# Attention over a long context: how the row maxima get into the shifted queries

## The chip, the cores and the metric

One core of a Trainium2 chip runs the whole program. The metric is device time in microseconds, the median of several executions. The engines of the core are TensorE (PE; PEld is its weight load), VectorE (DVE), ScalarE (ACT), GpSimd (POOL) and SyncE (SP, which here only issues transfers). Each takes its instructions in its own order and waits for the others by semaphores.

## The reference, cut to what matters

The program is two layers of a model with 32 sequences of 64 positions and 256 features. The change lies in its first part, an attention from each sequence over its own context of 1601 rows of 64 features:

```python
q_r = jnp.einsum('bshq,hqr->bhsr', q_big, W_qr)
k_r = jnp.einsum('bld,hdr->bhlr', kv_r, W_kr)
scores = jnp.einsum('bhsr,bhlr->bhsl', q_r, k_r)
attn = jax.nn.softmax(scores, axis=-1)
ctx_c = jnp.einsum('bhsl,bld->bhsd', attn, kv_r)
```

There are 16 heads, so one sequence has 16 x 64 = 1024 query columns, and all heads share the 1601 rotated context rows as keys and as values. The softmax takes the largest score of each query column off before the exponential.

## The kernel before, in words

`attend` works through 32 blocks, one for each sequence. Two blocks (j = 0 and j = 1) make a pair t, and 16 pairs make the stage, which runs from about 300 to 1427 us. Weights are folded into the queries in earlier stages, so a block reads ready queries from memory.

**Operands.** Keys and queries are each split into a high and a low half in f16. `k_parts` holds the high halves of the keys on partitions 0 to 63 and the low ones on 64 to 127; `q_twice` holds the high halves of the queries on both. `k_ones` holds a row of ones on partition 0 and the high halves of the keys on 64 to 127; `q_shift` holds the negated maxima of the query columns on partition 0 and the low halves of the queries on 64 to 127. Two matmuls that add up in PSUM, `k_parts` with `q_twice` (L1035) and `k_ones` with `q_shift` (L1037), so give scores from which the maximum is already taken off.

**Two passes.** While block b's exponentials run, the maxima of block b + 1 are found. TensorE's `sequence` goes through the 13 chunks of 128 keys (the last has 65). At each chunk it makes the scores of the chunk (512 query columns at a time), some scores for the maxima of the next block (`max_scores`, L1015, 32 units from chunk 3 to chunk 11), and the values of the chunk before (`add_values`, L1048). ScalarE makes the exponentials (L944). VectorE reduces each unit to its maxima (`take_max`, L791), GpSimd and VectorE add up the exponentials of the chunks (`add_chunk`, L742 and L840; `add_both`, L847, joins the two), and in chunk 1 of the next block TensorE turns that sum into the denominators (`sum_added`, L1058), which VectorE inverts (L807) and multiplies with the values (L815). In every second block TensorE projects the finished pair (`project`, L1065) in chunk 9, and VectorE adds the result to the residual (`add_tile`, L822) and takes its statistics (`measure_tile`, L132).

**The end of a block.** VectorE joins the partial maxima (`finish_max`, L797) and negates them (L798): 128 partitions by 8 numbers, one for each of the 8 tiles of 128 query columns. In chunk 12, TensorE waits for them and turns them by a matmul with the identity (`turn_max`, L1022) into `max_turn`, 8 partitions by 128, in the PSUM bank of the sums; behind it come the values of chunks 11 and 12. ScalarE copies `max_turn` to `max_rows` in f16 (`keep_max`, L925), between the two halves of the last exponential, and SP transfers these 8 rows into the one row of `q_shift` (`load_max`, L691). The next block's first scores wait for that transfer (`max_in`). On VectorE, `finish_max` is followed by the low half of the keys two blocks on (`split_keys`, L784), then by the last running sums (`finish_adds`: L840 twice and L847).

**Order.** All orders are written out by hand, as straight code in Python functions with one hardware loop over the pairs on each engine. VectorE's loop runs over TILES - 1 = 15 pairs.

Of the kernel before, what the change touches and what calls it, by code (L numbers as in the profile page):

```python
# [23 lines left out]
P = 128  # L24
# [562 lines left out]
def attend(nc, keep, queries, w3, context):  # L587
# [45 lines left out]
    with ExitStack() as ctx:  # L633
# [13 lines left out]
        part_max, row_max = sb("part_max", [P, QTILES, 4]), sb("row_max", [P, QTILES])  # L647
        neg_max, max_rows = sb("neg_max", [P, QTILES]), sb("max_rows", [QTILES, P], F16)
        probs = [sb(f"probs{i}", [P, QCOLS]) for i in range(SLOTS)]
# [9 lines left out]
        q_cleared, k_cleared = sem("q_cleared"), sem("k_cleared")  # L659
        q_in, max_in = ([sem(f"{n}{j}") for j in range(PAIR)] for n in ("q_in", "max_in"))  # L660
        roped, copied, ones_ready = sem("roped"), sem("copied"), sem("ones_ready")
        split_hi, split_lo = sem("split_hi"), sem("split_lo")
        keys_turned, keys_hi, wide_read = sem("keys_turned"), sem("keys_hi"), sem("wide_read")
        wide_scores, neg_max_ready = sem("wide_scores"), sem("neg_max_ready")
        max_turned, max_rows_ready = sem("max_turned"), sem("max_rows_ready")
        scores_ready, probs_ready, probs_used = sem("scores_ready"), sem("probs_ready"), sem("probs_used")
# [6 lines left out]
        @block.sync  # L673
        def _(sp):
            def load_context(t, j):
                b = t * PAIR + j
                sp.wait_ge(roped, b + 1)
                context.load(sp, b, j)

            def load_queries(t, j):  # L680
                b = t * PAIR + j

                sp.wait_ge(probs_used, b * KEY_CHUNKS + KEY_CHUNKS)
                for dst, rows in ((q_twice[j][0:D_C, :], 0), (q_twice[j][D_C:P, :], 0), (q_shift[j][D_C:P, :], 1)):
                    sp.dma_start(dst, queries[rows * D_C:(rows + 1) * D_C, b, :, :].rearrange("p h s -> p (h s)")
                                 ).then_inc(q_in[j], DMA)

            def load_max(t, j):
                b = t * PAIR + j
                sp.wait_ge(max_rows_ready, b + 1)  # L690
                sp.dma_start(q_shift[j][0:1, :].rearrange("p (i q) -> p i q", i=QTILES),  # L691
                             max_rows[:]).then_inc(max_in[j], DMA)

            sp.wait_ge(q_cleared, 1)
            load_queries(0, 0)
            with sp.Fori(0, TILES - 1) as t:
                for j in range(PAIR):
                    load_context(t + 1, j)
                    load_max(t, j)
                    load_queries(t + j, 1 - j)  # L700
            load_max(TILES - 1, 0)
            load_queries(TILES - 1, 1)
            load_max(TILES - 1, 1)

# [58 lines left out]
        def _(dve):  # L763
# [8 lines left out]
            for j in range(PAIR):  # L772
                last = nc.vector.memset(k_ones[j][0:1, :], 1.0)
            last.then_inc(k_cleared, 1)
# [19 lines left out]
            def finish_max(t, j):  # L794
                b = t * PAIR + j
                dve.wait_ge(wide_read, b * UNITS + (UNITS + RING))
                order(nc.vector.tensor_reduce(row_max[:], part_max[:], AX_X, ALU.max))  # L797
                nc.vector.tensor_scalar(neg_max[:], row_max[:], -1.0, None, ALU.mult).then_inc(neg_max_ready, 1)  # L798
                dve.wait_ge(neg_max_ready, b + 1)

            def invert(t, j, q):
# [52 lines left out]
            def take_all(t, j, running, before, finished):  # L854


                if before:
                    for q in range(QUARTERS):
                        invert(*before, q)
                for piece in range(len(PIECES)):  # L860
                    for i in units_of(piece):
                        take_max(t, j, i)
                    if before and piece == DIVIDE_PIECE:
                        divide(*before)
                    if running and piece == ADD_PIECE:
                        add_chunk(*running, 0)
                if finished is not None:
                    add_tile(finished)
                finish_max(t, j)

            split_keys(0, 0)
            take_all(0, 0, None, None, None)
            split_keys(0, 1)
            take_all(0, 1, (0, 0), None, None)
            order.ended(1)
            with dve.Fori(0, TILES - 1) as t:
                order.at(t, PAIR)
                for j in range(PAIR):
                    split_keys(t + 1, j)
                    finish_adds(t, j)  # L880
                    take_all(t + 1, j, (t + j, 1 - j), (t, j), t if j == 1 else None)
                measure_tile(t)
            order.ended(TILES - 1)
            for j in range(PAIR):
# [11 lines left out]
        def _(act):  # L896
# [24 lines left out]

            def keep_max(t, j):
                b = t * PAIR + j
                act.wait_ge(max_turned, b + 1)
                nc.scalar.copy(max_rows[:], max_turn).then_inc(max_rows_ready, 1)  # L925

            def exps(t, j, c, turned):
                b = t * PAIR + j
# [11 lines left out]
                for half in range(2):  # L940
                    if half == 1 and turned:
                        keep_max(*turned)
                    act.wait_ge(scores_ready, b * EXPS + 2 * c + half + 1)
                    nc.scalar.activation(probs[slot][0:rows, half * HALF_Q:(half + 1) * HALF_Q], score[half][0:rows, :],  # L944
                                         ACT.Exp).then_inc(probs_ready, 1)
# [7 lines left out]
            def sequence(t, j, following, before, two_after):  # L953
                if before:
                    keep_values(*before)
                for c in range(KEY_CHUNKS):
                    exps(t, j, c, following if c == MAX_STEP else None)
                    if following:
# [16 lines left out]
            copy_values(0, 0)  # L975
            keep_max(0, 0)
            sequence(0, 0, (0, 1), None, (1, 0))
# [9 lines left out]
        def _(pe):  # L987
# [37 lines left out]
            def scores(t, j, c):  # L1025
                b = t * PAIR + j
                n = rows_of(c)
                if c == 0:
                    pe.wait_ge(q_in[j], t * (3 * DMA) + 3 * DMA)
                    pe.wait_ge(max_in[j], t * DMA + DMA)  # L1030
                for half in range(2):
                    if c >= 1:
                        pe.wait_ge(probs_ready, b * EXPS + 2 * c - 1 + half)
# [35 lines left out]
            def sequence(t, j, following, before, finished):  # L1069
                for c in range(KEY_CHUNKS):  # L1070
# [5 lines left out]
                    if following and c == 0:  # L1076
                        for f in fills_at(1):
                            turn_keys(*following, f)
                    if following and c == MAX_STEP:
                        if finished is not None:  # L1080
                            pe.wait_ge(tile_added, finished + 1)
                        turn_max(*following)
                    for i in pairs:
                        max_scores(*following, i)
                    if c >= 1:
                        add_values(t, j, c - 1)
                    if before and c == ADDED_STEP:
# [1824 lines left out]
```

## Time and profile before

| | us |
|---|---|
| median of 3 runs | 2686.83 (2681.96 to 2696.82) |
| profiled execution | 2687.37 |
| its span | 2685.6 |
| busy in the span: PE, DVE, ACT, POOL | 2306.9, 2087.0, 1395.4, 1505.5 |
| L791, maxima of a unit: VectorE | 516.8, 1024 times |
| L944, exponentials: ScalarE | 456.0, 832 times |
| L1048, values: TensorE | 443.1, 1664 times |

In the profile, a group is a line of the kernel on one engine with the tiles that it writes and reads, its busy time, the mean duration of one, and the idle time of the engine just before it with what ended it. Matmuls are pipelined: the next one starts before the recorded end of the one in front, so idle time in front of a matmul is counted from a modelled end.

### The profile page before, as it was taken

The page shows a single profiled execution, that of the slowest core. Times are in us where ns is not written, and L with a number is a line of the kernel's source. Part 1 is how long each engine was busy: PE and PEld are TensorE (multiplying, and loading weights), DVE is VectorE, ACT ScalarE, POOL GpSimd, SP SyncE. Part 2 cuts the span into 40 slices and gives each one's busy share as a digit, 9 for nine tenths or more (in the row PEclk, how much of TensorE's full clock was granted, in tenths as well). Part 3 has the DMA queues.
Part 4 walks back from the last instruction along what each step waited for, and adds up shares of the span by engine and source line. Part 5 has one row for each costly group of instructions (what it writes and reads, how often), then busy time and mean ns, then how long its engine had stood idle before and what let it go on. Part 6 is the DMA issues. An engine that isn't in the chain of part 4 may idle for free. (4 is left out here: it accounts for less than half of the span.)

```text
span 2685.6 us, 50876 instructions
## 1 busy us (share of the span) xinstructions
PE 2306.9 (86%) x16041; PEld 1237.0 (46%) x16041; DVE 2087.0 (78%) x3863; ACT 1395.4 (52%) x2743; POOL 1505.5 (56%) x1059
## 2 busy tenths in 40 slices
PE   7999599999999999999996786499999688688654
PEld 4444123222233232322223555499998466566443
DVE  6888677887777877777775995788887887577677
ACT  2111265555555555555552443488887565344365
POOL 1766477777777777777763442377776763000022
PEclk9999699999999999999997885699999699788887
DMA  5000000000000000000000001577886210000000
GB/s 187 1 0 0 24 25 24 19 19 22 24 24 24 24 24 24 24 24 24 18 6 0 1 0 36 214 270 266 265 262 186 64 49 22 1 0 0 1 8 24
DMA packets 57401, 149.76 MB, mean 56 GB/s; under 512 B 15024, under 2 KB 31216, under 8 KB 51056
## 3 DMA queue, kind: packets, MB, share of 16 engines
q0 software_dynamic: 14352, 88.49, 10.1%
q1 hardware_dynamic: 42976, 60.39, 7.6%
q8 instruction: 36, 0.59, 0.1%
q14 instruction: 37, 0.30, 0.0%
HBM read 119.67 MB, written 16.52 MB: 51 GB/s over the span
## 5 line engine op out<-in xcount | busy, mean ns | idle before, releaser
L944 ACT ACTIVATE xa0a_probs<-xa0a_score 128x512 f32<-128x512 f32 (+1 forms) x832 | 456.0, 597 | 412.4 <-PE xa0a_score L1037 411.6
L791 DVE TENSOR_REDUCE xa0a_part_max<-xa0a_wide 128x1 f32<-128x400 f32 (+1 forms) x1024 | 516.8, 565 | 160.0 <-PE xa0a_wide L1015 160.0
L742 POOL TENSOR_TENSOR xa0a_pool_added<-xa0a_pool_added,xa0a_probs 128x1024 f32<-128x1024 f32 x224 | 553.9, 2473 | 45.8 <-ACT xa0a_probs L944 31.8
L1048 PE MATMUL xa0a_value<-xa0a_probs,xa0a_values 128*64 128x512 f32 (+1 forms) x1664 | 443.1, 617 | 0.0
L1035 PE MATMUL xa0a_score<-xa0a_q_twice,xa0a_k_parts 128*128 128x512 f16 (+1 forms) x832 | 321.3, 386 | 10.7 <-ACT xa0a_probs L944 9.5
L1037 PE MATMUL xa0a_score<-xa0a_q_shift,xa0a_k_ones 128*128 128x512 f16 (+1 forms) x832 | 316.3, 380 | 0.0
L1035 PEld LDWEIGHTS xa0a_score<-xa0a_q_twice,xa0a_k_parts 128*128 128x128 f16 (+1 forms) x832 | 81.4, 98 | 357.6 <-ACT xa0a_probs L944 296.8
L742 POOL TENSOR_TENSOR xa0a_pool_added<-xa0a_probs 128x1024 f32<-128x1024 f32 x32 | 75.3, 2353 | 266.3 <-ACT xa0a_probs L944 266.3
L1867 PE MATMUL moep_made<-moep_x_t,moep_in_hi 128*128 128x256 f16 x1316 | 199.5, 275 | 4.4 <-issue 2.8
L1730 POOL TENSOR_TENSOR moep_hidden_lo<-moep_hidden,moep_hidden_hi 128x256 f16<-128x256 f32 x141 | 139.2, 1000 | 60.6 <-ACT moep_hidden_hi L1762 59.9
L1015 PE MATMUL xa0a_wide<-xa0a_k_parts,xa0a_q_twice 64*128 64x401 f16 (+1 forms) x512 | 142.6, 342 | 18.5 <-DVE xa0a_part_max L791 12.9
L807 DVE RECIPROCAL xa0a_sums<-xa0a_sums 128x128 f32<-128x128 f32 x128 | 108.8, 919 | 63.9 <-PE xa0a_sums L1058 63.9
L1048 PEld LDWEIGHTS xa0a_value<-xa0a_probs,xa0a_values 128*64 128x64 f32 (+1 forms) x1664 | 82.2, 134 | 140.9 <-ACT xa0a_probs L944 100.5
L234 POOL TENSOR_TENSOR ff_rstd<-ff_var_eps,keep_half_power 128x16 f32<-128x16 f32 x1 | 2.9, 2908 | 254.2 <-DVE ff_var_eps L242 254.2
L1015 PE MATMUL xa0a_wide<-xa0a_k_ones,xa0a_q_twice 64*128 64x400 f16 x512 | 142.6, 342 | 0.0
L546 ACT ACTIVATE xa_queries<-xa0m_folded 64x512 f32 x64 | 37.9, 593 | 199.4 <-PE xa0m_folded L571 199.0
L1867 PEld LDWEIGHTS moep_made<-moep_x_t,moep_in_hi 128*128 128x128 f16 x1316 | 127.5, 98 | 19.5 <-issue 3.1
L560 PE MATMUL xa0m_wide<-xa0q_x_hi,xa0q_w 128*96 (+1 forms) x512 | 132.6, 381 | 1.8 <-DVEq L507 1.8
L1794 DVE SCALAR_TENSOR_TENSOR moep_in_lo<-moe_raw,moep_in_hi 128x896 f16<-128x896 f32 x94 | 101.8, 1084 | 35.8 <-ACT moep_in_hi L1745 35.8
L1867 PE MATMUL moep_made<-moep_x_t,moep_in_lo 128*128 128x256 f16 x658 | 127.2, 275 | 0.3 <-DVE moep_in_lo L1794 0.3
L501 POOL TENSOR_TENSOR xa0m_rot<-xa0m_parts 96x512 f32<-96x512 f32 x64 | 81.3, 1270 | 72.5 <-DVE xa0m_parts L517 72.5
L1716 POOL DMA_INDIRECT moep_gathered<-token_rows,moe_token_list x94 | 90.7, 965 | 44.6 <-POOLq L71 22.4
(349 smaller groups left out, 5189.9 us busy)
## 6 DMA issues: line engine op xcount, KB each, us to landing
xa_kv<-in_ctx SPq DMA_DIRECT2D x32, 384.0 KB
lowered_rows<-moep_result SPq DMA_DIRECT2D x47, 256.0 KB, 3.1
xa0a_q_twice<-xa_queries SPq DMA_DIRECT2D x64, 128.0 KB, 2.3
xa0f_tall<-in_fold_tall SPq DMA_DIRECT2D x16, 384.0 KB, 3.0
xa0a_q_shift<-xa_queries SPq DMA_DIRECT2D x32, 128.0 KB, 2.2
keep_x<-in_x SPq DMA_DIRECT2D x4, 512.0 KB, 6.7
token_rows<-moer_rows SPq DMA_DIRECT2D x16, 128.0 KB, 1.7
keep_w_gating<-in_w_gating SPq DMA_DIRECT2D x1, 2048.0 KB, 15.1
```

What stands on the lines that cost most here:

```text
L560: last = nc.tensor.matmul(wide[h % 2][half][0:HALF, 0:SPAN], w1[:, w, c, h, half * HALF:(half + 1) * HALF], part[:, c, bass.ds(s * SPAN, S ...
L742: nc.gpsimd.tensor_tensor(pool_added[:], so_far[:], probs[(c + j) % SLOTS][:], ALU.add).then_inc(pool_adds, 1)
L791: nc.vector.tensor_reduce(part_max[:, i // 4, i % 4:i % 4 + 1], wide[(FILLS + i) % RING][:, 0:n], AX_X, ALU.max).then_inc(wide_read, 1)
L807: last = nc.vector.reciprocal(sums[:, cols], sums[:, cols])
L944: nc.scalar.activation(probs[slot][0:rows, half * HALF_Q:(half + 1) * HALF_Q], score[half][0:rows, :], ACT.Exp).then_inc(probs_ready, 1)
L1015: nc.tensor.matmul(wide[(FILLS + i + e) % RING][:, 0:hi - lo], q_twice[j][rows, i // 4 * P:(i // 4 + 1) * P], keys[j][rows, lo:hi], start= ...
L1035: nc.tensor.matmul(score[half][0:n, :], k_parts[j][:, c * P:c * P + n], q_twice[j][:, cols], start=True, stop=False)
L1037: nc.tensor.matmul(score[half][0:n, :], k_ones[j][:, c * P:c * P + n], q_shift[j][:, cols], start=False, stop=True).then_inc(scores_ready, 1)
L1048: last = nc.tensor.matmul(value[half * D_C:(half + 1) * D_C, :], values[j][0:n, c, :], probs[(c + j) % SLOTS][0:n, half * HALF_Q:(half + 1 ...
L1730: nc.gpsimd.tensor_tensor(hidden_lo[u][:, c, :], hidden[c][:], hidden_hi[u][:, c, :], ALU.subtract).then_inc(lo_ready, 1)
L1794: nc.vector.scalar_tensor_tensor(cut(in_lo[u]), cut(raw_in[r]), W_SCALE, cut(in_hi[u]), ALU.mult, ALU.subtract).then_inc(in_lo_ready, 1)
L1867: last = nc.tensor.matmul(made[c][:, part, :], w[u][:, k, 2 * c + part, :], x_t[u][:, half * CD + k, :], start=(n == 0), stop=(n == len(st ...
```

## The change

The turned maxima go to `q_shift` in another form and by another engine. Instead of one row of 1024 numbers, `q_shift` holds 8 rows on partitions 0 to 7: row i has the maxima of tile i in the columns of tile i and zeros elsewhere, and `k_ones` has 8 rows of ones to match. VectorE writes these rows (`place_max`) by two multiplications: `max_turn`, repeated over four tiles, times the identity's rows, repeated over the 128 columns of a tile. ScalarE's copy, the tile `max_rows` and SP's transfer are gone, and the scores of each half of the columns wait for that half's multiplication.

Three things are moved. On TensorE, the values of chunk 11 and the scores for maxima come ahead of `turn_max` in chunk 12. On VectorE, `add_tile` comes ahead of the last piece of reductions and no longer between these and `finish_max`; `split_keys` and `place_max` follow `finish_max`, and `measure_tile` comes behind them. VectorE's loop has 14 rounds and a last one written out behind it.

```diff
-                nc.vector.memset(k_ones[j][0:1, :], 1.0)
+                nc.vector.memset(k_ones[j][0:QTILES, :], 1.0)
...
+            def place_max(t, j):
+                b = t * PAIR + j
+                dve.wait_ge(max_turned, b + 1)
+                for half in range(2):
+                    tiles = slice(half * QTILES // 2, (half + 1) * QTILES // 2)
+                    shape = [QTILES, QTILES // 2, P]
+                    nc.vector.tensor_tensor(q_shift[j][0:QTILES, :].rearrange("p (i q) -> p i q", i=QTILES)[:, tiles, :],
+                                            max_turn.unsqueeze(1).to_broadcast(shape),
+                                            ident[0:QTILES, tiles].unsqueeze(2).to_broadcast(shape),
+                                            ALU.mult).then_inc(max_placed, 1)
...
                 for piece in range(len(PIECES)):
+                    if finished is not None and piece == len(PIECES) - 1:
+                        add_tile(finished)
                     for i in units_of(piece):
                         take_max(t, j, i)
...
-                if finished is not None:
-                    add_tile(finished)
                 finish_max(t, j)
+
+            def period(t, last):
+                finish_adds(t, 0)
+                take_all(t + 1, 0, (t, 1), (t, 0), None)
+                split_keys(t + 1, 1)
+                place_max(t + 1, 0)
+                finish_adds(t, 1)
+                take_all(t + 1, 1, (t + 1, 0), (t, 1), t)
+                if not last:
+                    split_keys(t + 2, 0)
+                place_max(t + 1, 1)
+                measure_tile(t)
...
             split_keys(0, 1)
+            place_max(0, 0)
             take_all(0, 1, (0, 0), None, None)
+            split_keys(1, 0)
+            place_max(0, 1)
             order.ended(1)
-            with dve.Fori(0, TILES - 1) as t:
+            with dve.Fori(0, TILES - 2) as t:
                 order.at(t, PAIR)
-                for j in range(PAIR):
-                    split_keys(t + 1, j)
-                    finish_adds(t, j)
-                    take_all(t + 1, j, (t + j, 1 - j), (t, j), t if j == 1 else None)
-                measure_tile(t)
-            order.ended(TILES - 1)
+                period(t, False)
+            order.ended(TILES - 2)
+            period(TILES - 2, True)
...
-            def keep_max(t, j):
-                b = t * PAIR + j
-                act.wait_ge(max_turned, b + 1)
-                nc.scalar.copy(max_rows[:], max_turn).then_inc(max_rows_ready, 1)
-
-            def exps(t, j, c, turned):
+            def exps(t, j, c):
...
                 for half in range(2):
-                    if half == 1 and turned:
-                        keep_max(*turned)
...
                 if c == 0:
                     pe.wait_ge(q_in[j], t * (3 * DMA) + 3 * DMA)
-                    pe.wait_ge(max_in[j], t * DMA + DMA)
                 for half in range(2):
+                    if c == 0:
+                        pe.wait_ge(max_placed, b * 2 + half + 1)
...
+                    for i in pairs:
+                        max_scores(*following, i)
+                    if c >= 1:
+                        add_values(t, j, c - 1)
                     if following and c == MAX_STEP:
                         if finished is not None:
                             pe.wait_ge(tile_added, finished + 1)
                         turn_max(*following)
-                    for i in pairs:
-                        max_scores(*following, i)
-                    if c >= 1:
-                        add_values(t, j, c - 1)
```

SP's `load_max`, with its three calls, and the semaphores `max_in` and `max_rows_ready` are taken out as well.

## Rows read from the trace of the kernel before

**Rows 1.** Windows: stretch, PE, PEld, DVE, ACT, POOL busy, clock, DMA.
```profile
602.00:671.00 69.00, 66.97 (x328) 20.55 (x326) 55.05 (x91) 39.00 (x70) 50.88 (x24) 1.00 0.09 23
```

**Rows 2.** Waits, 500 to 1100 us: waiting, releaser, us, times, longest.
```profile
PE xa0a_sums L1022 <- DVE xa0a_neg_max L798: 8.9, 17, 0.7
...
PE xa0a_score L1035 <- ACT xa0a_probs L944: 5.2, 18, 0.3
...
PE xa0a_wide L1015 <- DVE xa0a_part_max L791: 3.5, 9, 0.4
```

**Rows 3.** Timeline, end A: start, us, engine, line, operation, count, idle before.
```profile
599.78 0.20 DVE L798 TENSOR_SCALAR xa0a_neg_max<-xa0a_row_max 128x8 f32<-128x8 f32 x1
...
600.04 0.38 PE L1022 MATMUL xa0a_sums<-keep_ident,xa0a_neg_max 128*8 128x128 f32 x2 [0.40 <-DVE xa0a_neg_max L798]
600.10 1.02 DVE L784 TENSOR_TENSOR xa0a_split<-xa0a_rotated,xa0a_split 128x832 f16<-128x832 f32 x1
...
600.35 1.98 PE L1048 MATMUL xa0a_value<-xa0a_probs,xa0a_values 128*64 128x512 f32 x8
600.46 0.26 ACT L925 CAST xa0a_max_rows<-xa0a_sums 8x128 f16<-8x128 f32 x1 [0.63 <-PE xa0a_sums L1022]
...
601.05 2.47 DVE L840 TENSOR_TENSOR xa0a_vector_added<-xa0a_vector_added,xa0a_probs 128x1024 f32<-128x1024 f32 x2
...
602.72 0.38 PE L1035 MATMUL xa0a_score<-xa0a_q_twice,xa0a_k_parts 128*128 128x512 f16 x1
...
603.55 1.23 DVE L847 TENSOR_TENSOR xa0a_vector_added<-xa0a_vector_added,xa0a_pool_added 128x1024 f32<-128x1024 f32 x1
...
605.94 1.03 PE L1058 MATMUL xa0a_sums<-xa0a_vector_added,xa0a_ones 128*64 128x512 f32 x4
...
609.24 0.39 PE L1035 MATMUL xa0a_score<-xa0a_q_twice,xa0a_k_parts 128*128 128x512 f16 x1 [0.29 <-ACT xa0a_probs L944]
```

**Rows 4.** Timeline, end B.
```profile
635.18 0.41 DVE L822 TENSOR_TENSOR keep_x<-keep_x,xa0a_sums 128x256 f32 x1
...
635.72 0.17 DVE L798 TENSOR_SCALAR xa0a_neg_max<-xa0a_row_max 128x8 f32<-128x8 f32 x1
...
636.04 0.38 PE L1022 MATMUL xa0a_sums<-keep_ident,xa0a_neg_max 128*8 128x128 f32 x2 [0.66 <-DVE xa0a_neg_max L798]
636.18 0.43 DVE L132 BATCH_NORM_STATS2 xa0a_stats<-keep_x  x1 [0.28 <-DVE xa0a_neg_max L798]
...
636.68 1.02 DVE L784 TENSOR_TENSOR xa0a_split<-xa0a_rotated,xa0a_split 128x832 f16<-128x832 f32 x1
...
638.72 0.38 PE L1035 MATMUL xa0a_score<-xa0a_q_twice,xa0a_k_parts 128*128 128x512 f16 x1
...
640.13 1.22 DVE L847 TENSOR_TENSOR xa0a_vector_added<-xa0a_vector_added,xa0a_pool_added 128x1024 f32<-128x1024 f32 x1
...
641.93 1.03 PE L1058 MATMUL xa0a_sums<-xa0a_vector_added,xa0a_ones 128*64 128x512 f32 x4
...
642.56 2.35 POOL L742 TENSOR_TENSOR xa0a_pool_added<-xa0a_probs 128x1024 f32<-128x1024 f32 x1 [8.85 <-ACT xa0a_probs L944]
...
645.23 0.39 PE L1035 MATMUL xa0a_score<-xa0a_q_twice,xa0a_k_parts 128*128 128x512 f16 x1 [0.29 <-ACT xa0a_probs L944]
```

**Rows 5.** Timeline of TensorE ahead of the first block's scores.
```profile
329.94 0.59 PE L1035 MATMUL xa0a_score<-xa0a_q_twice,xa0a_k_parts 128*128 128x512 f16 x1 [0.67 <-DMA xa0a_q_shift<-xa0a_max_rows]
```

**Rows 6.** Timeline of VectorE, two instructions of L517.
```profile
221.67 0.68 DVE L517 TENSOR_TENSOR xa0m_parts<-xa0m_wide,xa0q_sin_q 96x512 f32<-96x512 f32 x1
222.27 0.68 DVE L517 TENSOR_TENSOR xa0m_parts<-xa0m_wide,xa0q_cos_q 96x512 f32<-96x512 f32 x1
```

**Rows 7.** VectorE's groups by form: busy us, mean ns of one, idle before.
```profile
L1216 DVE SCALAR_TENSOR_TENSOR pa_centred<-pa_sums,pa_rot 128x512 f32<-128x512 f32 x16 | 14.3, 892 | 0.6
...
L773 DVE MEMSET xa0a_k_ones<- 1x1601 f16 x2 | 2.8, 1393 | 0.7 <-DVE xa0a_k_ones L769 0.4 <-issue 0.3
...
L766 DVE MEMSET xa0a_q_shift<- 128x512 uint32 x2 | 1.0, 485 | 1.0 <-PEq L71 0.9
```

More of the change, by code:

```diff
@@ L647, in attend @@
         part_max, row_max = sb("part_max", [P, QTILES, 4]), sb("row_max", [P, QTILES])
-        neg_max, max_rows = sb("neg_max", [P, QTILES]), sb("max_rows", [QTILES, P], F16)
+        neg_max = sb("neg_max", [P, QTILES])
         probs = [sb(f"probs{i}", [P, QCOLS]) for i in range(SLOTS)]
@@ L659, in attend @@
         q_cleared, k_cleared = sem("q_cleared"), sem("k_cleared")
-        q_in, max_in = ([sem(f"{n}{j}") for j in range(PAIR)] for n in ("q_in", "max_in"))
+        q_in = [sem(f"q_in{j}") for j in range(PAIR)]
         roped, copied, ones_ready = sem("roped"), sem("copied"), sem("ones_ready")
@@ L664, in attend @@
         wide_scores, neg_max_ready = sem("wide_scores"), sem("neg_max_ready")
-        max_turned, max_rows_ready = sem("max_turned"), sem("max_rows_ready")
+        max_turned, max_placed = sem("max_turned"), sem("max_placed")
         scores_ready, probs_ready, probs_used = sem("scores_ready"), sem("probs_ready"), sem("probs_used")
@@ L686, in load_queries @@
                                  ).then_inc(q_in[j], DMA)
-            def load_max(t, j):
-                b = t * PAIR + j
-                sp.wait_ge(max_rows_ready, b + 1)
-                sp.dma_start(q_shift[j][0:1, :].rearrange("p (i q) -> p i q", i=QTILES),
-                             max_rows[:]).then_inc(max_in[j], DMA)
             sp.wait_ge(q_cleared, 1)
@@ L698, in _ @@
                     load_context(t + 1, j)
-                    load_max(t, j)
                     load_queries(t + j, 1 - j)
-            load_max(TILES - 1, 0)
             load_queries(TILES - 1, 1)
-            load_max(TILES - 1, 1)
         @block.gpsimd
@@ L772, in _ @@
             for j in range(PAIR):
-                last = nc.vector.memset(k_ones[j][0:1, :], 1.0)
+                last = nc.vector.memset(k_ones[j][0:QTILES, :], 1.0)
             last.then_inc(k_cleared, 1)
@@ L920, in copy_values @@
                 nc.scalar.copy(values[j][:], rotated[j][:]).then_inc(copied, 1)
-            def keep_max(t, j):
-                b = t * PAIR + j
-                act.wait_ge(max_turned, b + 1)
-                nc.scalar.copy(max_rows[:], max_turn).then_inc(max_rows_ready, 1)
-            def exps(t, j, c, turned):
+            def exps(t, j, c):
                 b = t * PAIR + j
@@ L956, in sequence @@
                 for c in range(KEY_CHUNKS):
-                    exps(t, j, c, following if c == MAX_STEP else None)
+                    exps(t, j, c)
                     if following:
@@ L975, in _ @@
             copy_values(0, 0)
-            keep_max(0, 0)
             sequence(0, 0, (0, 1), None, (1, 0))
```

## Prediction

> **What bounds the kernel now.** Read the windows first, one per pair of sequences, to find which engine sets the pace of the stage that is changed. In a typical one TensorE is busy for 66.97 of 69 us at a granted clock of 1.00, the higher level of 2.4 GHz, and VectorE for 55.05 [rows 1]. So TensorE's order of instructions is the bound, and only time in which TensorE stands still can be won. The waits come next: between 500 and 1100 us (some nine pairs) TensorE's matmuls wait in three places only [rows 2]. The turned maxima (L1022) wait for VectorE's negated maxima (L798), 17 times, 8.9 us; the scores of the fourth chunk wait for ScalarE, 18 times, 5.2 us; the maxima's own scores wait for VectorE, 9 times, 3.5 us. The first is what the change goes for. Last comes the timeline around two block ends, since a wait on an in-order engine is worth only what the next wait leaves of it.
>
> There are two kinds of block end, in turn. Kind A is followed by an even block [rows 3], kind B by an odd one [rows 4]; B carries the finished pair's residual add (L822) in front of the maxima and its statistics (L132) behind them. L1022 starts with an idle time of 0.40 us in front in A and 0.66 us in B. What follows it on TensorE is the same in both: the values of the last two chunks, the turning of the next keys, the first scores, and 3.2 us behind these the sums (L1058), which need VectorE's sum of all exponentials (L847). In A, L847 ends at 603.55 + 1.23 = 604.78 and L1058 starts at 605.94: VectorE is 1.16 us early. In B, 640.13 + 1.22 = 641.35 stands against 641.93: 0.58 us early. That is the whole slack behind L1022, and the change spends it twice: TensorE comes earlier, VectorE later.
>
> **What goes.** ScalarE's copy (L925) stands between the two halves of the last exponential; without it the second half comes earlier, where nothing was waiting for it that is on TensorE's path. SP's transfer goes too; TensorE waited for it for 0.67 us ahead of the first block, where no values lie in front of the scores [rows 5], and nowhere in the waits of rows 2. I count the 0.67 us once as gained. SP's query loads are still held by the same count of used exponentials, so their place does not move.
>
> **Values first.** The values of the last but one chunk move ahead of L1022. In A eight value matmuls and the turning take 602.72 - 600.35 = 2.37 us to the first scores [rows 3], one chunk's four estimated at 0.96 us. That is more than 0.40 or 0.66 us, so L1022 no longer waits, and TensorE has the first scores 0.40 us earlier in A (602.32) and 0.66 us in B (638.06). L1022 itself moves to 600.04 - 0.40 + 0.96 = 600.60 in A and 636.34 in B. ScalarE saw its result 0.42 us after its start (600.46 - 600.04), so VectorE can have it at 601.02 and 636.76.
>
> **The new work on VectorE.** Per block two multiplications of 8 partitions x 512 elements, f16 out of a PSUM operand and an SBUF operand, both repeated by a zero step. No row before has this form. The nearest is L517: 512 elements on 96 partitions, PSUM times a repeated SBUF table; one takes 0.68 us, and they start 0.60 us apart [rows 6]. Few partitions don't make it cheaper: a memset of one partition took 1.393 us for 1601 elements, 0.87 ns each, one of 128 partitions 0.485 us for 512, 0.95 ns each [rows 7]. From below I take that memset, 2 x 0.485 = 0.97 us; from above the dearest repeated operand at this size, L1216, 2 x 0.892 = 1.78 us. I take 2 x 0.60 = 1.20 us, the row of the nearest form. Eight rows of ones instead of one cost nothing, by the same memset rows.
>
> They stand behind the split of the next keys (L784) and ahead of the running sums (L840, L847). In A the split leaves VectorE at 601.05, just behind 601.02, so nothing is lost by waiting: the sums start at 602.25, L847 ends at 605.98, and L1058 can start at about 606.03 (0.05 us as between L798's end, 599.98, and L1022). TensorE alone would be there at 605.54. So L1058 waits 0.49 us and starts 0.09 us *later* than before. One thing is given back: the fourth chunk's scores waited 0.29 us for ScalarE [rows 3], whose chain begins with the first scores and so ends 0.40 us earlier; TensorE now gets there at 606.03 + (609.24 - 0.29 - 605.94) = 609.04, against 609.24. Net of A: -0.20 us.
>
> In B the residual add leaves the path of the maxima, to a place ahead of the last reductions, where VectorE stood idle; so L784 is done by about 636.7 and the multiplications start at 636.76, when the turned maxima arrive. With 1.20 us they end at 637.96. The statistics, now behind them, take 636.68 - 636.18 = 0.50 us, and I add 0.16 us for their wait (0.28 us idle in front of them, against 0.12 us from L798 to L784 in A): 638.62. Sums and L847 then take what they took, 641.35 - (636.68 + 0.95) = 3.72 us: 642.34, and L1058 starts at about 642.40, 0.47 us later than before, after a wait of 1.13 us (641.27 without it). The fourth chunk's scores: 642.40 + (645.23 - 0.29 - 641.93) = 645.41 against 645.23. Net of B: +0.18 us.
>
> What queues behind: while VectorE waits for the turned maxima, the running sums stand behind it, and L1058 waits for these. GpSimd's first sum of the next block waits for L847 too, but for the second exponential anyway, 642.56 [rows 4], later than 642.34. The first scores wait for the two multiplications: done at about 601.73 and 602.33 in A against scores at 602.32 and 0.43 us behind, so not late; and lateness there would only take the place of the wait at L1058.
>
> **Sum.** 16 ends of kind A x -0.20 = -3.2; 15 of kind B x +0.18 = +2.7; the start -0.67; together -1.2 us. The profiled execution took 2687.37 us (span 2685.6), 0.54 us above the median of the runs, so 2686.2 by the profile; I say 2686. Each 0.1 us that I am wrong in the multiplications moves it by 31 x 0.1 = 3.1 us: with 0.97 us 2679, with 1.78 us 2704.
>
> One rule would make it worse. Two instructions of L517 start 0.60 us apart where one lasts 0.68 us [rows 6]. The Trainium skill ("VectorE: DVE Perf Modes", The DRAIN you can't avoid) says that the next instruction starts only once the pipe of the one before is empty. The trace disagrees for this form; by the rule each end of a block would pay the full 0.68 us twice, and the sum would be 2691 instead of 2686 (rival 3).
>
> **Rivals.**
> 1. The gain arrives whole: TensorE is earlier by 0.40 and 0.66 us and L1058 does not wait. 16 x 0.40 + 15 x 0.66 + 0.67 = 17.0 us, 2670. For it: L1022's wait is the largest of its kind [rows 2]. Against it: the multiplications would have to fit into 0.71 us in A and 0.07 us in B. 7%.
> 2. Slower: the multiplications cost what the dearest repeated operand costs, 1.78 us, all of it in front of L1058: 2704. It is slower than before from 1.24 us on, and by over 0.5% from some 1.66 us. For it: a zero step on the innermost element, which L517 doesn't have. Against it: the cost at L517 is the usual one for 512 elements. 8%.
> 3. No overlap between VectorE's instructions: 2 x 0.68 us, 0.16 us more at 31 ends, 2691. 17%.
> 4. The change doesn't do what it says: the values in front wait for ScalarE instead, and the same time is lost at L1022: 2687. Against it: the values of that chunk follow the scores behind it without a wait now. 5%.
>
> **Numbers.** The forecast has the remaining 63%. The range leaves out most of rivals 1 and 2: 2677 to 2699. Half a per cent, 13 us, is about what a measurement of this kernel can tell from no change: faster by more needs rival 1, 0.08; slower by more needs rival 2, 0.08; within, 0.84.
>
> **What would show it.** Right: L1022 without idle time in front; two multiplications of some 0.68 us, 0.60 us apart; L1058 waiting for L847, about 0.5 us in A and 1.1 us in B; the wait for ScalarE at the fourth chunk's scores gone; TensorE's busy share unchanged. Wrong: no wait at L1058 (rival 1), multiplications above 0.8 us (rival 2), or a wait of the first scores for them that L1058 doesn't absorb.

## The result and the profile after

The changed kernel took 2674.89 us (10 runs, 2668.99 to 2685.95) against 2687.18 us for the kernel before (10 runs, 2681.96 to 2696.82): a ratio of 0.9953 with an interval of 0.994 to 0.9965, so 12.3 us less. That is just within the half per cent that the forecast named, with an interval that reaches beyond it, and 2.1 us below the range: the forecast of 2686 us was wrong. Single runs lie up to 17 us apart, more than the whole effect. So I also read the **stage length** in each profile, from the first block's turned maxima to the last projection. The first fence has these two rows of the kernel before, the second the same two of the changed one (timeline of TensorE: start, us, engine, line, operation, count, idle before).

```profile
327.11 0.60 PE L1022 MATMUL xa0a_sums<-keep_ident,xa0a_neg_max 128*8 128x128 f32 x2 [1.83 <-DVE xa0a_neg_max L798]
...
1429.96 5.10 PE L1065 MATMUL xa0a_sums<-xa_w,xa0a_mixed 128*128 128x256 f32 x16 [4.29 <-DVE xa0a_mixed L815]
```

```profile
329.31 0.59 PE L1028 MATMUL xa0a_sums<-keep_ident,xa0a_neg_max 128*8 128x128 f32 x2 [1.83 <-DVE xa0a_neg_max L789]
...
1420.96 5.22 PE L1072 MATMUL xa0a_sums<-xa_w,xa0a_mixed 128*128 128x256 f32 x16 [4.29 <-DVE xa0a_mixed L817]
```

1429.96 - 327.11 = 1102.85 us became 1420.96 - 329.31 = 1091.65: 11.20 us less, out of 12.7 by which the profiled span is shorter (2685.6 to 2672.9). A second profile of the changed kernel gave 1091.62, so this length, repeated to 0.03 us in this one pair of profiles, tells effects that the medians can't. It is "the stage" below. The profiled execution took 2674.70 us.

The page of the changed kernel (busy time of each engine, share, count), and its window of one pair (as [rows 1]):

```profile
PE 2312.9 (87%) x16041; PEld 1236.6 (46%) x16041; DVE 2117.2 (79%) x3927; ACT 1387.9 (52%) x2711; POOL 1506.0 (56%) x1059
```

```profile
602.00:671.00 69.00, 67.95 (x335) 20.89 (x334) 57.49 (x96) 39.45 (x71) 50.90 (x24) 1.00 0.10 26
```

VectorE has 30.2 us more work (2117.2 - 2087.0) and the program is shorter all the same, since TensorE, busy for 67.95 of 69 us instead of 66.97, sets the pace. The waits of TensorE's matmuls between 500 and 1100 us (as [rows 2]):

```profile
PE xa0a_sums L1065 <- DVE xa0a_vector_added L849: 7.9, 18, 0.6
...
PE xa0a_wide L1021 <- DVE xa0a_part_max L782: 1.5, 9, 0.2
```

The wait for the turned maxima (8.9 us) and that for ScalarE at the fourth chunk (5.2) are gone, one for the denominators has come (7.9), and the maxima's own scores wait 1.5 us instead of 3.5. Lines have moved: L1058 of the kernel before is L1065 now, L1022 is L1028, L1015 L1021, L1048 L1055, L784 L775, L791 L782, L847 L849, and the running sums L840 are L842. The negation L798 is L789, and L798 now names the new multiplications. End A and end B of the changed kernel (as [rows 3] and [rows 4]):

```profile
596.33 2.02 DVE L782 TENSOR_REDUCE xa0a_part_max<-xa0a_wide 128x1 f32<-128x401 f32 x4 [0.74 <-PE xa0a_wide L1021]
...
599.40 0.39 PE L1028 MATMUL xa0a_sums<-keep_ident,xa0a_neg_max 128*8 128x128 f32 x2
...
599.88 1.27 DVE L798 TENSOR_TENSOR xa0a_q_shift<-xa0a_sums,keep_ident 8x512 f16<-8x512 f32 x2
...
601.08 2.46 DVE L842 TENSOR_TENSOR xa0a_vector_added<-xa0a_vector_added,xa0a_probs 128x1024 f32<-128x1024 f32 x2
...
601.18 0.38 PE L1042 MATMUL xa0a_score<-xa0a_q_twice,xa0a_k_parts 128*128 128x512 f16 x1
...
603.49 1.08 PE L1055 MATMUL xa0a_value<-xa0a_probs,xa0a_values 128*64 128x512 f32 x4
...
604.85 1.08 PE L1065 MATMUL xa0a_sums<-xa0a_vector_added,xa0a_ones 128*64 128x512 f32 x4 [0.28 <-DVE xa0a_vector_added L849]
```

```profile
631.80 2.02 DVE L782 TENSOR_REDUCE xa0a_part_max<-xa0a_wide 128x1 f32<-128x401 f32 x4
...
635.34 1.27 DVE L798 TENSOR_TENSOR xa0a_q_shift<-xa0a_sums,keep_ident 8x512 f16<-8x512 f32 x2
...
636.53 0.40 DVE L132 BATCH_NORM_STATS2 xa0a_stats<-keep_x  x1
...
636.65 0.38 PE L1042 MATMUL xa0a_score<-xa0a_q_twice,xa0a_k_parts 128*128 128x512 f16 x1
...
636.87 2.45 DVE L842 TENSOR_TENSOR xa0a_vector_added<-xa0a_vector_added,xa0a_probs 128x1024 f32<-128x1024 f32 x2
...
638.95 1.08 PE L1055 MATMUL xa0a_value<-xa0a_probs,xa0a_values 128*64 128x512 f32 x4
...
639.35 1.23 DVE L849 TENSOR_TENSOR xa0a_vector_added<-xa0a_vector_added,xa0a_pool_added 128x1024 f32<-128x1024 f32 x1
...
640.63 1.08 PE L1065 MATMUL xa0a_sums<-xa0a_vector_added,xa0a_ones 128*64 128x512 f32 x4 [0.60 <-DVE xa0a_vector_added L849]
640.65 2.36 POOL L733 TENSOR_TENSOR xa0a_pool_added<-xa0a_probs 128x1024 f32<-128x1024 f32 x1 [8.39 <-DVE xa0a_vector_added L849]
...
664.36 2.02 DVE L782 TENSOR_REDUCE xa0a_part_max<-xa0a_wide 128x1 f32<-128x401 f32 x4 [0.74 <-PE xa0a_wide L1021]
```

Two multiplications take 1.27 us and the sums begin 1.20 us behind the first. To put the same place of both kernels beside each other, I count from the last reductions of each end. In the kernel before these are the first two rows, and the third is where the next ones stand:

```profile
597.50 2.02 DVE L791 TENSOR_REDUCE xa0a_part_max<-xa0a_wide 128x1 f32<-128x401 f32 x4 [0.77 <-PE xa0a_wide L1015]
...
633.25 2.02 DVE L791 TENSOR_REDUCE xa0a_part_max<-xa0a_wide 128x1 f32<-128x401 f32 x4 [0.41 <-PE xa0a_wide L1015]
...
666.25 2.02 DVE L791 TENSOR_REDUCE xa0a_part_max<-xa0a_wide 128x1 f32<-128x401 f32 x4 [0.77 <-PE xa0a_wide L1015]
```

From the reductions to the denominators, and from there to the next reductions, in us:

| | before | after | difference | predicted |
|---|---|---|---|---|
| A, to the denominators | 605.94 - 597.50 = 8.44 | 604.85 - 596.33 = 8.52 | +0.08 | +0.09 |
| A, from there on | 27.31 | 26.95 | -0.36 | -0.29 |
| B, to the denominators | 641.93 - 633.25 = 8.68 | 640.63 - 631.80 = 8.83 | +0.15 | +0.47 |
| B, from there on | 24.32 | 23.73 | -0.59 | -0.29 |

A pair is 0.72 us shorter, 15 pairs 10.8 us; the start gives 0.87 (first scores behind the first turning: 329.94 - 327.11 = 2.83 us before, by [rows 5], and 331.27 - 329.31 = 1.96 after).

### The profile page after: what moved, and what is told of

It reads as the page before. It is cut to its first block and busy times, and to the rows that moved or that the text cites. A ratio compares the mean times of both kernels' runs of the same rounds, so it can differ in the third digit from the quotient of the medians.

```text
span 2672.9 us, 50782 instructions
## 1 busy us (share of the span) xinstructions
PE 2312.9 (87%) x16041; PEld 1236.6 (46%) x16041; DVE 2117.2 (79%) x3927; ACT 1387.9 (52%) x2711; POOL 1506.0 (56%) x1059
## 5 line engine op out<-in xcount | busy, mean ns | idle before, releaser
L782 DVE TENSOR_REDUCE xa0a_part_max<-xa0a_wide 128x1 f32<-128x400 f32 (+1 forms) x1024 | 515.5, 565 | 146.1 <-PE xa0a_wide L1021 144.9
L1055 PE MATMUL xa0a_value<-xa0a_probs,xa0a_values 128*64 128x512 f32 (+1 forms) x1664 | 448.6, 618 | 0.0
L1021 PE MATMUL xa0a_wide<-xa0a_k_parts,xa0a_q_twice 64*128 64x401 f16 (+1 forms) x512 | 142.6, 342 | 15.2 <-DVE xa0a_part_max L782 9.5
L1055 PEld LDWEIGHTS xa0a_value<-xa0a_probs,xa0a_values 128*64 128x64 f32 (+1 forms) x1664 | 82.2, 134 | 131.7 <-ACT xa0a_probs L951 79.2
L1021 PE MATMUL xa0a_wide<-xa0a_k_ones,xa0a_q_twice 64*128 64x400 f16 x512 | 142.6, 342 | 0.0
```

The source lines that it names most:

```text
L782: nc.vector.tensor_reduce(part_max[:, i // 4, i % 4:i % 4 + 1], wide[(FILLS + i) % RING][:, 0:n], AX_X, ALU.max).then_inc(wide_read, 1)
L1021: nc.tensor.matmul(wide[(FILLS + i + e) % RING][:, 0:hi - lo], q_twice[j][rows, i // 4 * P:(i // 4 + 1) * P], keys[j][rows, lo:hi], start= ...
L1055: last = nc.tensor.matmul(value[half * D_C:(half + 1) * D_C, :], values[j][0:n, c, :], probs[(c + j) % SLOTS][0:n, half * HALF_Q:(half + 1 ...
```

## The experiments

My theory: the gain over the forecast lies in B, where the statistics cost less than 0.66 us, and in the middle of the block, where GpSimd sets the length of one of VectorE's sums. The rivals: values first alone bring it, or the eight rows alone.

**e1: the rows, without values first.** The changed kernel with TensorE's old order; the moves on VectorE stay.

```diff
+                    if following and c == MAX_STEP:
...
+                        turn_max(*following)
...
                         add_values(t, j, c - 1)
-                    if following and c == MAX_STEP:
...
-                        turn_max(*following)
```

> The changed kernel with one part undone: on TensorE the turning of the maxima stands again ahead of the values of chunk 11. Theory (the sum of the exponentials on VectorE, which the denominators wait for, sets the end of a block; the turning is early enough either way): the wait comes back to the turning, 0.4 to 0.5 us, and goes from the denominators (0.28 us in A to nearly none, 0.60 us in B to about 0.2 us). What is lost is only that ScalarE's chain begins later: 0.28 us in A, 0.07 us in B, together some 5 us, a ratio to the kernel before of about 0.997. Rival (the order on TensorE is the gain): 0.40 us in A and 0.55 us in B are lost, some 15 us, ratio 1.001.

2680.26 us, ratio 0.9966 (0.9951 to 0.9981); the stage is 6.3 us longer than in the changed kernel. Its waits:

```profile
PE xa0a_sums L1028 <- DVE xa0a_neg_max L789: 7.3, 17, 0.5
...
PE xa0a_wide L1021 <- DVE xa0a_part_max L782: 3.3, 9, 0.4
...
PE xa0a_sums L1065 <- DVE xa0a_vector_added L849: 1.9, 9, 0.2
```

The turned maxima are waited for again, and the denominators hardly. The rival that values first is worth 15 us by itself falls. The maxima's own scores wait 3.3 us again instead of 1.5. Two rows of an end B, the last reductions and GpSimd's first sum, show why:

```profile
633.57 2.02 DVE L782 TENSOR_REDUCE xa0a_part_max<-xa0a_wide 128x1 f32<-128x401 f32 x4
...
642.64 2.36 POOL L733 TENSOR_TENSOR xa0a_pool_added<-xa0a_probs 128x1024 f32<-128x1024 f32 x1 [8.59 <-ACT xa0a_probs L951]
```

With later scores it is ScalarE's exponential that releases GpSimd again, 642.64 - 633.57 = 9.07 us behind the reductions instead of 640.65 - 631.80 = 8.85. The denominators of B stand where they stood, 8.83 us behind them, so it is behind these that B loses.

**e4: values first alone, in the kernel before.** The same lines of TensorE moved the other way, with copy and transfer kept.

```diff
-                    if following and c == MAX_STEP:
...
-                        turn_max(*following)
...
                         add_values(t, j, c - 1)
+                    if following and c == MAX_STEP:
...
+                        turn_max(*following)
```

> The kernel before with one part of the change alone: the values of chunk 11 ahead of the turning; copy and transfer of the maxima as before. Theory (the transfer, 2.6 us from the turning to the first scores, then lands too late): the wait at the turning goes, the first scores wait for the transfer, 0.43 us later than before in A and 0.17 us in B, so 16 x 0.43 + 15 x 0.17 = 9 us slower than the kernel before, ratio 1.0035. Rival (values first is worth its 0.40 and 0.66 us by itself): 16 us faster, ratio 0.994.

2699.93 us, ratio 1.0043 (1.0028 to 1.0058); stage 12.9 us longer than in the kernel before. Slower as I expected, but by another way than the transfer. The end of a block in this kernel:

```profile
603.87 0.39 PE L1022 MATMUL xa0a_sums<-keep_ident,xa0a_neg_max 128*8 128x128 f32 x2
...
604.29 0.26 ACT L925 CAST xa0a_max_rows<-xa0a_sums 8x128 f16<-8x128 f32 x1 [1.16 <-PE xa0a_sums L1022]
...
605.09 0.65 PE L1048 MATMUL xa0a_value<-xa0a_probs,xa0a_values 65*64 65x512 f32 x2 [0.83 <-ACT xa0a_probs L944]
```

ScalarE's copy stands in front of the second half of the last exponential and waits 1.16 us for a turning that now comes later; the values of that chunk then wait 0.83 us, 15.0 us in 18 waits between 500 and 1100 us. So the parts don't add up: the change without values first (e1) gives -4.9 us in the stage (1097.94 against 1102.85), the order alone +12.9, both together -11.2. That the copy's place comes free, which the prediction counted as nothing, is what makes values first possible; this is read from these waits, and no run keeps the copy beside the eight rows.

**e2: statistics ahead of the multiplications.**

```diff
+                measure_tile(t)
                 if not last:
                     split_keys(t + 2, 0)
                 place_max(t + 1, 1)
-                measure_tile(t)
```

> The changed kernel with the residual's statistics again right behind the maxima, ahead of the split of the keys and the eight rows. Theory (these statistics cost VectorE's chain 0.34 us where they now stand and 0.64 us more idle and busy time where they stood, so that moving them pays for a part of the new rows): in ends of kind B the denominators wait 0.3 us more, some 0.9 us, and the kernel is 15 x 0.3 = 4.5 us slower than the changed one, ratio 0.997. Rival (the statistics are off the path): no difference, ratio 0.9953, wait as now 0.60 us.

2676.9 us, 0.9954 (0.9937 to 0.9971); stage +1.8 us, 0.12 per end B, where I had expected 4.5 and 0.3.

```profile
632.63 0.43 DVE L132 BATCH_NORM_STATS2 xa0a_stats<-keep_x  x1 [0.28 <-DVE xa0a_neg_max L789]
632.97 1.01 DVE L775 TENSOR_TENSOR xa0a_split<-xa0a_rotated,xa0a_split 128x832 f16<-128x832 f32 x1
```

In front of the statistics stands the idle time of 0.28 us that the kernel before has [rows 4]. Behind two multiplications there is none. But the next instruction starts 0.34 us behind them here as in the changed kernel (636.87 - 636.53), not 0.50 as in [rows 4]. What makes that other 0.16 us, e6 tells.

**e6: the end of VectorE's loop between statistics and split,** as before the change; otherwise as e2.

```diff
             def period(t, last):
+                split_keys(t + 1, 0)
+                place_max(t, 1)
                 finish_adds(t, 0)
...
-                if not last:
-                    split_keys(t + 2, 0)
-                place_max(t + 1, 1)
                 measure_tile(t)
...
```

> The changed kernel with the statistics right behind the maxima again and the end of VectorE's loop between these statistics and the split of the keys, as it lay before the change. Theory (of the 0.66 us that the prediction gave the statistics only 0.34 us are theirs; 0.16 us were the wait in front, already undone in the run with the statistics first, and 0.16 us the loop's end, which VectorE stands idle for only where short work lies in front of it): from the first scores to the denominators 4.26 us in B, 0.16 us more than with the statistics first and 0.28 us more than after the change; ratio 0.997. Rival (the loop's end costs nothing, the 0.16 us belonged to the statistics): 4.10 us.

2679.17 us, 0.995 (0.9932 to 0.9969); stage +4.2 us, as expected (0.28 us at 15 ends).

```profile
632.57 0.43 DVE L132 BATCH_NORM_STATS2 xa0a_stats<-keep_x  x1 [0.28 <-DVE xa0a_neg_max L789]
633.08 1.03 DVE L775 TENSOR_TENSOR xa0a_split<-xa0a_rotated,xa0a_split 128x832 f16<-128x832 f32 x1
```

Statistics to split: 0.51 us with the loop's end between them, 0.34 without. As the median over the ends B, the first scores come 0.18 us later for it (1.98 us behind the turning against 1.80), and the way from there to the denominators is 4.10 us, as in e2, not the 4.26 I expected. So of the 0.66 us which the prediction charged for the statistics 0.34 are their own; the runs put the wait at 0.12 and the loop's end at 0.16 (the stages of e6 and e2) to 0.18. In the changed kernel wait and loop's end stand elsewhere.

**e3: GpSimd's first sum about 1 us later,** which touches no work on TensorE's path directly.

```diff
                 if k == 0:
                     pool.wait_ge(vector_adds, b * VECTOR_ADDS + VECTOR_ADDS)
+                    pool.wait_ge(sums_ready, b + 1)
```

> The changed kernel with GpSimd's first sum of each block held until the denominators of the block before are made, about 1 us later than now. GpSimd is idle 6 to 8 us ahead of that sum. Theory (the running sum that VectorE makes in the middle of a block meets GpSimd's sums and is held until the one that runs is done, so GpSimd's phase sets how far VectorE falls back, and in odd blocks TensorE waits for it): that sum lasts about 2.9 us instead of 1.85, TensorE's wait in the odd blocks grows from 0.16 to about 1.2 us, 15 x 1.05 = 16 us slower than the changed kernel, ratio 1.001. In even blocks the projection covers it. Rival (GpSimd has slack, the shorter wait after the change has another cause): no difference, ratio 0.9953.

2692.39 us, ratio 1.001 (0.9995 to 1.0026); stage +17.65 us, close to the 16 expected. GpSimd's first sum, the GpSimd sum that runs when VectorE begins its middle one (L843 here), that middle sum, and the next waits of the maxima's scores:

```profile
644.02 2.35 POOL L734 TENSOR_TENSOR xa0a_pool_added<-xa0a_probs 128x1024 f32<-128x1024 f32 x1 [9.54 <-PE xa0a_sums L1066]
...
659.68 5.63 POOL L734 TENSOR_TENSOR xa0a_pool_added<-xa0a_pool_added,xa0a_probs 128x1024 f32<-128x1024 f32 x2 [0.23 <-ACT xa0a_probs L952]
...
660.11 3.00 DVE L843 TENSOR_TENSOR xa0a_vector_added<-xa0a_probs 128x1024 f32<-128x1024 f32 x1
...
664.14 0.34 PE L1022 MATMUL xa0a_wide<-xa0a_k_parts,xa0a_q_twice 64*128 64x401 f16 x1 [0.63 <-DVE xa0a_part_max L783]
...
665.10 0.34 PE L1022 MATMUL xa0a_wide<-xa0a_k_parts,xa0a_q_twice 64*128 64x400 f16 x1 [0.61 <-DVE xa0a_part_max L783]
```

An idle engine was delayed, and TensorE waited 0.63 and 0.61 us in an odd block, where the changed kernel has 1.5 / 9 = 0.17. The middle sum takes 3.00 us where the like sum L847 takes 1.22 [rows 4]. The same rows of the kernel before, where the sum takes 2.07, and of the changed kernel, where it takes 1.85:

```profile
658.21 8.06 POOL L742 TENSOR_TENSOR xa0a_pool_added<-xa0a_pool_added,xa0a_probs 128x1024 f32<-128x1024 f32 x3 [0.23 <-POOL xa0a_rotated L728]
...
659.56 2.07 DVE L840 TENSOR_TENSOR xa0a_vector_added<-xa0a_probs 128x1024 f32<-128x1024 f32 x1
```

```profile
656.31 8.06 POOL L733 TENSOR_TENSOR xa0a_pool_added<-xa0a_pool_added,xa0a_probs 128x1024 f32<-128x1024 f32 x3 [0.23 <-POOL xa0a_rotated L719]
...
657.90 1.85 DVE L842 TENSOR_TENSOR xa0a_vector_added<-xa0a_probs 128x1024 f32<-128x1024 f32 x1
```

In all three VectorE's sum ends 1.22 us after a point that lies 2.21 us behind the start of the GpSimd sum: 660.11 + 3.00 - 1.22 = 661.89 and 659.68 + 2.21 = 661.89; 660.41 and 660.42; 658.53 and 658.52. VectorE's sum stands still until GpSimd's running one is done. The Trainium skill ("SBUF — State Buffer", Who interferes with whom) says that a VectorE instruction with two inputs in SBUF contends with a GpSimd instruction that reads SBUF, and that such contention is an exclusive lock. The trace agrees with it, by these numbers.

**e7: the residual add behind the last reductions again.**

```diff
-                    if finished is not None and piece == len(PIECES) - 1:
-                        add_tile(finished)
...
+                if finished is not None:
+                    add_tile(finished)
                 finish_max(t, j)
```

> The changed kernel with the residual add again between the last reductions and the maxima. Theory (the chain from the last reductions to the denominators sets the end of B): the maxima come 0.20 us later in B, as before the change, and so do the eight rows and the denominators: 15 x 0.20 = 3 us slower than the changed kernel, ratio 0.9965, and the wait of the denominators 0.80 instead of 0.60 us. Rival (the eight rows wait for the turned maxima anyway, so the maxima have room): no difference.

2680.36 us, 0.9954 (0.9932 to 0.9976); stage +2.8 us, 3.0 expected; first scores to denominators in B 4.18 us against 3.98, by the median over the ends. The profile shows the step; the medians can't resolve it. Undone singly, the moves of the statistics, the loop's end and the residual add thus lengthen the stage by 1.8, 2.4 (e6 less e2) and 2.8 us, values first by 6.3. No run has the eight rows with none of these moves, so what the rows are worth alone stays open.

**e5: a shorter chain on VectorE at both ends.** The split of the keys ahead of the last reductions, and one running sum out of `finish_adds` into the time in which VectorE waits for the turned maxima.

```diff
+                    if ahead and piece == len(PIECES) - (1 if finished is None else 2):
+                        split_keys(*ahead)
...
-                split_keys(t + 1, 1)
...
+                add_chunk(t, 1, 1)
                 place_max(t + 1, 0)
...
```

> The changed kernel with VectorE's chain behind the maxima shortened, all work kept: the split of the next keys is done before the last reductions (before the last piece in odd blocks, before the last but one in even blocks, where VectorE stands idle for over 3 us during the projection), and the running sum of chunk 11 goes ahead of the eight rows, in the time in which VectorE would wait for the turned maxima. Theory (what is left at a block's end is the chain from the maxima to the sum of the exponentials): the denominators no longer wait, 0.28 us in A and 0.60 us in B; then ScalarE's chain from the first scores sets the fourth chunk's scores, 6.51 us behind them, so 0.22 us in A and 0.46 us in B are won, 10 us less than the changed kernel, ratio 0.9915. Rival (TensorE's order is already the bound after the change, the waits before the denominators are covered): no difference, ratio 0.9953.

2680.36 us, 0.9965 (0.9946 to 0.9985); stage 4.9 us *longer* than in the changed kernel, where 10 us less were expected. The expectation fell. In odd blocks the split lands on GpSimd's sums:

```profile
662.99 1.75 DVE L775 TENSOR_TENSOR xa0a_split<-xa0a_rotated,xa0a_split 128x832 f16<-128x832 f32 x1
```

It too has two inputs in SBUF, and takes 1.75 us instead of 1.03 as in e6, with the maxima behind it. The wait for the denominators did go; those for ScalarE and for the turned maxima came back for it, and the maxima's scores wait 3.6 us instead of 1.5. How the 4.9 us divide between these, no run separates.

```profile
PE xa0a_score L1046 <- ACT xa0a_probs L955: 5.2, 18, 0.3
PE xa0a_wide L1025 <- DVE xa0a_part_max L782: 3.6, 9, 0.4
PE xa0a_sums L1032 <- DVE xa0a_neg_max L789: 1.6, 9, 0.2
```

**e8: e5, and ScalarE's copy of the keys one chunk later,** to clear the first of these three.

```diff
-    ONES_STEP, COPY_STEP = 1, 4
+    ONES_STEP, COPY_STEP = 2, 4
```

> The same, and ScalarE copies the high halves of the keys to the second operand one chunk later, behind the third chunk's exponentials. Theory: that takes the 1.53 us copy out of the chain that holds the fourth chunk's scores, and what is won rises to 0.4 us in A and 0.8 us in B, 17 to 18 us less than the changed kernel, ratio 0.9885. Rival (something else, such as VectorE's inversions, holds the fourth chunk): as with the shortened chain alone, 0.9915.

2679.1 us, 0.9954 (0.9937 to 0.997); stage 5.2 us longer than in the changed kernel, where 17 to 18 us less were expected. The fourth chunk is free, and the maxima's scores wait for the copy instead:

```profile
PE xa0a_wide L1025 <- ACT xa0a_k_ones L935: 6.4, 18, 0.4
```

**e9: the shorter chain at ends B alone,** where the split in the even block meets less of GpSimd; ends A as in the changed kernel.

```diff
+                    if ahead and piece == len(PIECES) - 2:
+                        split_keys(*ahead)
...
+                add_chunk(t + 1, 0, 1)
                 place_max(t + 1, 1)
```

> The changed kernel with VectorE's chain shortened in ends of kind B alone: the split of the next keys in the pause that the projection leaves it, the running sum of chunk 11 ahead of the eight rows; A stays as after the change. Theory: the denominators of B no longer wait, ScalarE's chain then holds the fourth chunk's scores 6.52 us behind the first ones, 0.45 us earlier than after the change; GpSimd's first sum is again released by ScalarE, 17.0 us ahead of VectorE's running sum in the middle, which so lasts 2.1 us instead of 1.85, and TensorE waits 0.38 us instead of 0.16 there. Net 0.23 us in B, 15 x 0.23 = 3.5 us less than the changed kernel measured beside it. Rival (what the run with both kinds shortened gave back was given back in B too): no gain or a loss.

2669.91 us, 0.9927 (0.9913 to 0.9941); stage 1088.50, 3.15 us shorter than in the changed kernel (3.5 expected). Its waits:

```profile
PE xa0a_wide L1026 <- DVE xa0a_part_max L782: 3.6, 9, 0.4
PE xa0a_score L1047 <- ACT xa0a_probs L956: 2.6, 9, 0.3
PE xa0a_sums L1070 <- DVE xa0a_vector_added L849: 2.4, 9, 0.3
```

The denominators wait in A alone, and 2.1 us of the maxima's wait come back (3.6 against 1.5): L849 now ends before the exponential, ScalarE releases GpSimd's first sum again (8.23 us idle in front of it), and the middle sum takes 2.09 us. It has the shortest stage of all versions and the lowest median.

**The changed kernel again, beside e9.**

> The changed kernel itself, on the same chip, to compare with: some 12 us faster than the kernel before, ratio 0.9953, by every theory.

2676.73 us, 0.9959 (0.9944 to 0.9973); stage 1091.62. Of the 6.8 us between this median and e9's the stage shows 3.1; the rest these runs don't resolve.

## Why the prediction was wrong

**Right.** The wait in front of the turned maxima went, and the denominators wait in its place. The profile counts 0.28 us in A and 0.60 in B from a modelled end. The prediction counted from start to start, by which the sums follow the values in front of them after 0.90 us without a wait (641.03 and 641.93 in the kernel before); so counted, A waits 604.85 - 603.49 - 0.90 = 0.46 us and B 640.63 - 638.95 - 0.90 = 0.78, against 0.49 and 1.13. The multiplications take 0.67 us each, 0.60 apart, so the row of L517 was the right one, though it has 96 partitions and these have 8. Rival 2 (1.78 us) is out. So is rival 3: 1.27 us for two is less than 2 x 0.67. The Trainium skill's paragraph that the prediction cites for it ("VectorE: DVE Perf Modes", The DRAIN you can't avoid) ends with an exception that the prediction left out: a next instruction that isn't "held", in that section's word, starts earlier. The trace agrees with the exception: two of 0.67 us start 0.60 us apart, and so do those of [rows 6]. Rival 4 is out by the waits. Ends A came out at +0.08 for +0.09, and the wait of the fourth chunk's scores was given back. Rival 1's 17 us came to two thirds, but not by its way: the denominators do wait. One sign of being right did not come: TensorE's busy share rose, from 66.97 to 67.95 of 69 us.

**Wrong, the first step: the statistics in B.** They were priced "636.68 - 636.18 = 0.50 us, and I add 0.16 us for their wait". They take 636.87 - 636.53 = 0.34: 0.32 us less at 15 ends, 4.8 us. The 0.50 of [rows 4] held the loop's end, which e6 puts back at 0.16 to 0.18 us; the wait costs 0.12 us where the short negation stands in front (e2), and nothing shows of it behind the multiplications. The diff says that the loop's end moves, but I read the duration across it.

**Wrong, the second step: "GpSimd's first sum of the next block waits for L847 too, but for the second exponential anyway, 642.56 [rows 4], later than 642.34", and with it nothing behind the fourth chunk.** I compared GpSimd's two releasers by their order alone. The 642.56 is the time of the kernel before, while the prediction itself has the first scores in B 0.66 us earlier, and so the exponential too. In the changed kernel they come 0.62 us earlier, the exponential (done at 639.19 + 1.13 = 640.32) is no longer the later one, and L849, done at 639.35 + 1.23 = 640.58, releases GpSimd's first sum: 640.65 - 631.80 = 8.85 us behind the reductions instead of 642.56 - 633.25 = 9.31. (The sums up to L849 did take what they took, 640.58 - 636.87 = 3.71 us for 3.72.) GpSimd's chain and the middle running sum, which GpSimd holds, end earlier, that sum takes 1.85 us for 2.07, and TensorE's wait in odd blocks falls from 3.5 / 9 = 0.39 to 1.5 / 9 = 0.17 us: 0.22 at 15 blocks, 3.3 us. That GpSimd's first start reaches TensorE by this way, e3 shows with a delay, and e1 by giving the release back to ScalarE.

**Smaller.** From the denominators on, each block is another 0.07 us shorter than these terms, 31 x 0.07 = 2.2 us. Of that, 0.05 us lies between the two halves of the fourth chunk's scores (0.49 us apart before, 0.44 after). It goes with the wait for ScalarE there: in e5, where that wait is back, they are 0.49 us apart, and in e8, where it is gone, 0.44. The other 0.02 stays open. The start gave 0.87 for 0.67.

Together 4.8 + 3.3 + 2.2 + 0.2 = 10.5, and -1.2 - 10.5 = -11.7 us, against -11.2 in the stage. What the median shows beyond that, about 1 us, lies outside the changed stage and within its spread.

## What to carry to other kernels

A duration read from one instruction's start to the next holds whatever stands between them, such as a loop's end or a wait; look at what fills it before it is charged to an instruction. Where VectorE and GpSimd both read operands from SBUF, follow a change of either one's start to the next place where their instructions meet, even half a block later and even on an engine that idles. And undo the parts one by one: here one part alone loses 12.9 us, the rest wins 4.9, and together they win 11.2.

## What the runs showed of the hardware

- A VectorE sum of 1.22 us took 1.85, 2.07 or 3.00 us by when GpSimd's running sum had begun: it ended 2.21 + 1.22 us behind that sum's start, to 0.01 us; delaying an engine that had stood idle for 8.4 us cost 17.65 us (e3).
- A multiplication of 8 partitions by 512 elements, out of PSUM and with two operands repeated by a zero step, took 0.67 us, as much as one of 96 partitions [rows 6].
- The end of VectorE's hardware loop cost 0.16 to 0.18 us between the statistics and the split (e2, e6), and a wait on the short instruction in front 0.12 us (e2).
